# Attention layer on one core: weights loaded from ScalarE's queue, x first on SyncE's, masks and layer 2's weights made behind batch 0's ranks

## The chip, the cores and the metric

One core of one Trainium2 chip runs the kernel. The time is the device time of one launch in microseconds, all loads and stores included; of several runs the median counts. A core has five engines, each with its own stream of instructions: TensorE (PE) multiplies, VectorE (DVE) and ScalarE (ACT) work on tiles, GpSimd (POOL) issues the transfers that go by lists of rows, and SyncE (SP) issues the others. They wait for one another by semaphores only.

## The reference

For each of 16 batches of 1024 nodes with 256 features (`x`), two attention layers follow one another, both behind a dense layer:

```python
out = relu(x @ mlp1_w + mlp1_b); residual = out          # 1024 x 512
h = relu(out) @ W_fc                                     # 512 x 512
e = leaky_relu(h @ a_fc[:F] + (h @ a_fc[F:]).T, 0.2)     # 1024 x 1024
out = elu(elu(softmax(e, axis=2) @ h)) + residual        # layer 1: no mask
out = relu(out @ mlp2_w + mlp2_b); residual = out        # 1024 x 256
...                                                      # layer 2: the same with W_hand, a_hand,
e = where(adj > 0, e, -9e15)                             # and with the mask adj (1024 x 1024)
out = relu(elu(elu(softmax(e, axis=2) @ h)) + residual)
result = layernorm(x + out)
```

## The kernel before

The 1024 nodes of a batch are eight tiles of 128 (`NT`), or four of 256 (`NQ`). Layer 1 has no mask, and the kernel computes its softmax without the 1024 x 1024 matrix: it ranks the nodes of a batch by their second logit (`rank`, `places`: the list `idx1`), writes the rows of `h` to memory in that order (`scatter`, GpSimd), reads them back sorted (`load_sorted`, SyncE), forms sums from both ends (`v_parts`, `u_low` on VectorE, `u_high` on ScalarE, `sums_u`, `sums_v` on TensorE), stores these as a table and gathers two rows for each node (`gather`, GpSimd). Layer 2 makes the whole matrix, with the mask `noD` (1 where there is no edge).

Every engine runs a function `body(i)` for i from -4 to 15. In it stand, written out by hand, the steps of up to four batches in different stages: batch i + 4 with its first two tiles of layer 1's dense part, batch i + 3 with the rest of it, its projections, ranks, scatter and sums, batch i + 2 between the gather and layer 2's projections, batch i + 1 with layer 2's attention and the norm. A step of a batch that is not there is left out, so that body(-4) is only the start of batch 0. An engine does its steps in exactly this order; a step that waits holds up all behind it.

What the change touches:

- **The loads at the start**, all on SyncE's queue: `w1` (`w1f`), the biases (`b1c`, `b2c`), `af` broadcast to all partitions (`afs`, in `o2f`), `W_fc` (`wfs`, in `rows`), ahead of body(-4) (L272 to L276). Body(-4) then loads three tiles of `x` (`load_x`, L194; the third waits for the first to be used). Behind body(-4) come layer 2's `ah`, `w2`, `wh`, two zero rows of the table, and the eight pieces of the adjacency matrix (`adjs`, L288), which lie until then in tiles that later stages use (`xm`, `g2row`, `vb`, `got`). The fourth tile of `x` follows in body(-3).
- **The preparation on VectorE.** Ahead of body(-4) it waits for `wf` and `af`, forms `W_fc @ a_fc` (`attention_columns`, L940, eight passes with `above` as a scratch row) and splits the weights into a high and a low part (`split`, L932, L934). Then body(-4) evacuates the first two tiles of layer 1's dense part (`o1_evac`, L605; ScalarE does the other half, L979) and makes their low parts (`o1_low`, L596). Behind body(-4) stand the split of `w2`, the columns of layer 2 and the eight masks (L957 to L966), and only behind these body(-3) with `o1_evac(0, 2)`.
- **ScalarE** begins with two waits (biases, constants) and then body(-4); its first activation (L979) brings in the table of functions that serves the whole program.
- **TensorE**: `mlp1(b, q, h)` (L315) is the dense part of tile q and half h, `proj1(b, t, a)` (L297 to L299) three matmuls for each of four slices. `proj1(0, 2, 1)` waits for VectorE's `o1_evac(0, 2)`. In a trace one float32 `mlp1` call shows as eight matmuls.

Of the kernel before, what the change touches and what calls it, by code (L numbers as in the profile page):

```python
# [17 lines left out]
P = 128  # L18
# [17 lines left out]
def gnn_layer_kernel(nc, xT, x, adj, adjT, w1, b1, w2, b2, wf, af, wh, ah, keep_dram, out):  # L36
# [20 lines left out]
    with ExitStack() as ctx:  # L57
# [87 lines left out]
        junkw = above[:, 0:H]  # L145
# [7 lines left out]
        def f(ap):  # L153
            return ap.bitcast(F32)
# [31 lines left out]
        def _(sp):  # L186
# [46 lines left out]

            def body(i):
# [4 lines left out]
                load_x(i + 3, 3)  # L239
                load_res(i + 1, 0)  # L240
# [31 lines left out]
            sp.dma_start(w1f[:, :, :], w1.rearrange("(k p) n -> p k n", p=P)).then_inc(S["ld_w0"], 16)  # L272
            sp.dma_start(b1c[:, :], b1).then_inc(S["ld_b"], 16)
            sp.dma_start(b2c[:, :], b2).then_inc(S["ld_b"], 16)
            sp.dma_start(flat(afs), af.partition_broadcast(P)).then_inc(S["ld_a"], 16)
            sp.dma_start(wfs, wf.rearrange("(k p) n -> p k n", p=P)).then_inc(S["ld_w1"], 16)  # L276
            for i in range(-4, B):
                body(i)
                if i == -4:
                    sp.dma_start(flat(ahs), ah.partition_broadcast(P)).then_inc(S["ld_ah"], 16)  # L280
                    w.wait_ge(S["wa_done"], 2 * KH)
                    sp.dma_start(w2s, w2.rearrange("(k p) n -> p k n", p=P)).then_inc(S["ld_w2"], 16)
                    sp.dma_start(whf[:, :, 0:O], wh.rearrange("(k p) n -> p k n", p=P)).then_inc(S["ld_w3"], 16)
                    w.wait_ge(S["zrow"], 1)
                    sp.dma_start(tab[0:1, 0:R], share[0:1, 0:R]).then_inc(S["st_zero"], 16)
                    sp.dma_start(tab[N:N + 1, R:2 * R], share[0:1, 0:R]).then_inc(S["st_zero"], 16)
                    for t in range(NT):
                        sp.dma_start(adjs[t], adj[t * P:(t + 1) * P, :]).then_inc(S["ld_adj"], 16)  # L288
# [303 lines left out]
        def _(dve):  # L592
# [210 lines left out]

            def body(i):
# [70 lines left out]
                places(i + 3)  # L875
                elu2(i + 1, 4)
# [54 lines left out]
            def split(hi, lo, src, parts):  # L931
                dve.tensor_copy(hi, src).then_inc(S["wh_done"], 1)  # L932
                w.wait_ge(S["wh_done"], parts)
                dve.tensor_tensor(lo, src, f(hi), ALU.subtract).then_inc(S["wl_done"], 1)  # L934

            def attention_columns(src, row, K, W, done):
                for k in range(K):
                    for a in range(2):
                        w.wait_ge(S["wa_done"], done)
                        dve.tensor_tensor_reduce(junkw[:, 0:W], src[:, k, :], row[:, a, :], 1.0, 0.0, ALU.mult,  # L940
                                                 ALU.add, wa[:, k, a:a + 1]).then_inc(S["wa_done"], 1)
                        done += 1
                w.wait_ge(S["wa_done"], done)

            w.wait_ge(S["ld_w1"], 16)
            w.wait_ge(S["ld_a"], 16)
            attention_columns(wfs, afs, KH, H, 0)
# [6 lines left out]
            for i in range(-4, B):  # L954
                body(i)
                if i == -4:
                    w.wait_ge(S["ld_w2"], 16)  # L957
                    split(w2h[:, :, :], w2l[:, :, :], w2s, 5)
                    w.wait_ge(S["ld_w3"], 16)
                    w.wait_ge(S["ld_ah"], 16)  # L960
                    attention_columns(whf[:, :, 0:O], ahs, KO, O, 2 * KH)
                    dve.tensor_copy(whf[:, :, O:C], wa[:, 0:KO, :]).then_inc(S["wl_done"], 1)
                    for t in range(NT):
                        w.wait_ge(S["ld_adj"], 16 * NT)
                        dve.tensor_scalar(noD[:, t, :], adjs[t], 0, None, ALU.is_le).then_inc(S["noD_done"], 1)
# [404 lines left out]
```

## Time and profile before

| | |
|---|---|
| median of 3 runs | 1987.82 us (1986.98 to 1988.26) |
| the profiled execution | 1987.56 us, its span 1985.8 us |
| busy share of the span | TensorE 93%, VectorE 79%, ScalarE 72%, GpSimd 19% |
| first projection matmul | 25.82 us |
| ranks of batch 0 done (`idx1`) | 79.51 us |
| first scatter of batch 0, last one's start | 80.60 us, 90.36 us |
| first matmul on sorted rows | 99.20 us |

A matmul's duration overlaps that of the next, so the pace is read from the starts. "Idle before <-releaser" tells how long an engine had stood still ahead of an instruction and whose semaphore came last.

### The profile page before, as it was taken

The page shows a single profiled execution, that of the slowest core. Times are in us where ns is not written, and L with a number is a line of the kernel's source. Part 1 is how long each engine was busy: PE and PEld are TensorE (multiplying, and loading weights), DVE is VectorE, ACT ScalarE, POOL GpSimd, SP SyncE. Part 2 cuts the span into 40 slices and gives each one's busy share as a digit, 9 for nine tenths or more (in the row PEclk, how much of TensorE's full clock was granted, in tenths as well). Part 3 has the DMA queues.
Part 4 walks back from the last instruction along what each step waited for, and adds up shares of the span by engine and source line. Part 5 has one row for each costly group of instructions (what it writes and reads, how often), then busy time and mean ns, then how long its engine had stood idle before and what let it go on. Part 6 is the DMA issues. An engine that isn't in the chain of part 4 may idle for free.

```text
span 1985.8 us, 37792 instructions
## 1 busy us (share of the span) xinstructions
PE 1849.9 (93%) x12736; PEld 1715.1 (86%) x12736; DVE 1567.7 (79%) x3435; ACT 1439.3 (72%) x2657; POOL 376.5 (19%) x442
## 2 busy tenths in 40 slices
PE   5697999999999999999999999999999999998865
PEld 4596999989898999989899998989999898987754
DVE  5264887979788897888889797888979788887855
ACT  1475777878787787878777787877777787776733
POOL 0111121122222112221211212121121212221100
PEclk8898999999999999999999999999999999988989
DMA  5262516153452615344251525435162543515201
GB/s 175 83 201 102 187 62 212 60 187 123 149 173 72 209 57 202 103 161 160 91 195 62 205 91 170 151 107 193 63 209 75 180 139 122 188 55 203 65 21 32
DMA packets 123331, 263.04 MB, mean 132 GB/s; under 512 B 13826, under 2 KB 30978, under 8 KB 123140
## 3 DMA queue, kind: packets, MB, share of 16 engines
q1 hardware_dynamic: 94468, 159.17, 23.8%
q0 software_dynamic: 28672, 101.47, 15.0%
q8 instruction: 103, 1.69, 0.4%
q14 instruction: 88, 0.72, 0.1%
HBM read 142.35 MB, written 118.23 MB: 131 GB/s over the span
## 4 chain that ended last, share of the span: by engine, by line
PE 55%; ACT 23%; issue 9%; DVE 8%; DMA 3%; POOL 1%; SPq 1%; ACTq 0%; POOLq 0%; DVEq 0%
PE pair L472 13%; PE pair L315 7%; PE pair L362 6%; PE pair L364 5%; PE pair L435 5%; PE pair L297 4%; PE pair L299 4%; PE pair L298 4%; PE pair L459 3%; ACT signs L1029 3%; ACT share L1067 2%; ACT eb L1132 2%; ACT share L1070 2%; ACT eb L1134 2%; DVE xb L596 2%
## 5 line engine op out<-in xcount | busy, mean ns | idle before, releaser
L472 PE MATMUL pair<-h,pt 128*128 128x256 f32 x2048 | 470.5, 383 | 0.0
L472 PEld LDWEIGHTS pair<-h,pt 128*128 128x128 f32 x2048 | 382.8, 192 | 50.3
L297 PE MATMUL pair<-wfh,o1h 128*128 128x258 f32 x1024 | 309.7, 302 | 8.9 <-DVE o1f L605 8.3
L298 PE MATMUL pair<-wfl,o1h 128*128 128x258 f32 x1024 | 290.6, 284 | 0.0
L299 PE MATMUL pair<-wfh,o1l 128*128 128x258 f32 x1024 | 290.0, 283 | 0.0
L315 PE MATMUL pair<-xf,w1f 128*128 128x256 f32 x1024 | 251.1, 390 | 15.6 <-DMA xf<-in_xT 12.9
L1284 POOL DMA_INDIRECT got<-sums,idx x128 | 148.1, 1157 | 513.1 <-DMA sums<-share 289.3
L315 PEld LDWEIGHTS pair<-xf,w1f 128*128 128x128 f32 x1024 | 188.9, 194 | 38.1 <-issue 16.3
L297 PEld LDWEIGHTS pair<-wfh,o1h 128*128 128x128 f32 x1024 | 194.1, 190 | 12.7 <-issue 9.8
L1115 ACT ACTIVATE xm<-xm,mn 128x1024 f32<-128x1024 f32 x128 | 146.7, 1146 | 72.8 <-DVE mn L753 72.8
L298 PEld LDWEIGHTS pair<-wfl,o1h 128*128 128x128 f32 x1024 | 195.1, 191 | 1.6
L459 PE MATMUL pair<-ident,xm 128*128 128x128 f32 x1024 | 161.5, 282 | 36.1 <-ACT pt L1123 21.0
L299 PEld LDWEIGHTS pair<-wfh,o1l 128*128 128x128 f32 x1024 | 195.0, 190 | 0.0
L750 DVE SCALAR_TENSOR_TENSOR xm<-g2row,g1s 128x1024 f32<-128x1024 f32 x128 | 164.7, 1287 | 29.4 <-ACT g2row L1108 26.7
L1292 POOL TENSOR_TENSOR rst<-bmv,epsc 128x2 f32<-128x2 f32 x64 | 19.3, 301 | 787.1 <-DVE bmv L793 688.6
L459 PEld LDWEIGHTS pair<-ident,xm 128*128 128x128 f32 x1024 | 122.2, 144 | 51.5 <-ACT pt L1123 25.6
L1271 POOL DMA_INDIRECT sorted_rows<-rows,idx x128 | 139.8, 1092 | 134.4 <-DVE idx L660 98.9
L753 DVE CUSTOM_DVE_ANT_0 xm<-xm,noD 128x1024 f32<-128x1024 f32 x128 | 156.8, 1225 | 4.4
L762 DVE COPY pt<-pair 128x512 f32<-128x512 f32 x128 | 87.8, 686 | 87.9 <-PE pair L459 87.7
L1132 ACT ACTIVATE eb<-pair,one,rz 128x256 f32<-128x256 f32 x128 | 72.0, 563 | 110.2 <-PE pair L472 90.5
L1029 ACT ACTIVATE signs<-share,fc 128x1024 int8<-128x1024 f32 x128 | 146.9, 1148 | 6.1
L297 PE MATMUL pair<-xb,w2h 128*128 128x256 f32 x512 | 150.7, 294 | 0.5 <-DVE xb L596 0.5
(132 smaller groups left out, 4641.8 us busy)
## 6 DMA issues: line engine op xcount, KB each, us to landing
sums<-share SPq DMA_DIRECT2D x256, 258.0 KB, 2.2
rows<-sorted_rows SPq DMA_DIRECT2D x128, 258.0 KB, 3.9
xf<-in_xT SPq DMA_DIRECT2D x64, 256.0 KB, 3.5
vb<-in_x SPq DMA_DIRECT2D x64, 256.0 KB, 3.1
out<-vb SPq DMA_DIRECT2D x64, 256.0 KB, 2.4
sorted_rows<-rows,idx POOLq DMA_INDIRECT x128, 2.8
got<-sums,idx POOLq DMA_INDIRECT x128, 5.1
got<-in_adj SPq DMA_DIRECT2D x3, 512.0 KB, 10.9
```

Source lines behind the costliest of these rows:

```text
L297: nc.tensor.matmul(dst, ah_, bh_, start=start, stop=False)
L298: nc.tensor.matmul(dst, ah_, bl_, start=False, stop=False)
L299: return nc.tensor.matmul(dst, al_, bh_, start=False, stop=stop)
L315: mm = nc.tensor.matmul(bank[h][:, (m % 2) * Q:(m % 2 + 1) * Q], w1f[:, k, c], xf[:, q % 2, k, :], start=k == 0, stop=k == KF - 1)
L459: mm = nc.tensor.transpose(bank[6][:, c * P:(c + 1) * P], xm[:, t % 2, n * P:(n + 1) * P], ident[:, :])
L472: mm = nc.tensor.matmul(bank[7][:, 0:O], pt[:, s, (c % 4) * P:(c % 4 + 1) * P], h2[:, c, 0:O], start=c == 0, stop=c == NT - 1)
L750: dve.scalar_tensor_tensor(y, g2row[:, 0, :], g1s[:, t:t + 1], g2row[:, 1, :], ALU.add, ALU.min)\
L753: dve.tensor_tensor_reduce(y, y, noD[:, t, :], GROW, 3e38, ALU.add, ALU.min, mn[:, t:t + 1])\
L1029: act.activation(signs[:, :], f2row, ACT.Sign, bias=fc[:, 0, t:t + 1], accum_out=sg[:, t:t + 1])\
L1115: act.activation(a, a, ACT.Exp, bias=mn[:, c], scale=-1.0, accum_out=zs[:, t, 0:1]).then_inc(S["p_exp"], 1)
L1271: pool.indirect_dma_start(rows_d, bass.IndirectOffsetOnAxis(ap=idx1[:, t:t + 1], axis=0), rows[:, t, :], None).then_inc(S[f"st_row{t}"], 16)
L1284: pool.indirect_dma_start(got[:, n % SG, :], None, tab, bass.IndirectOffsetOnAxis(ap=idx2[:, t:t + 1], axis=0))\
```

## The change

- The five loads of weights and biases go from SyncE to ScalarE, in the order `w1`, `wf`, `af`, `b1`, `b2`, ahead of its first waits.
- SyncE begins with `x`. The loads of layer 2 and of the adjacency matrix (`late_loads`) stand behind the fourth tile of `x`, in body(-3).
- VectorE's work for layer 2 (`late_weights`: the split of `w2`, four passes for the columns, a copy, eight masks) stands behind `places(0)` in body(-3). As a scratch row it uses `qb` (float32) in place of `above` (bfloat16), which TensorE still reads there.
- ScalarE does an exponential of one element behind its loads, which brings the table in ahead of the first tile.

```diff
+            def late_loads(b):
+                if b != 0:
+                    return
+                sp.dma_start(flat(ahs), ah.partition_broadcast(P)).then_inc(S["ld_ah"], 16)
+                w.wait_ge(S["wa_done"], 2 * KH)
+                sp.dma_start(w2s, w2.rearrange("(k p) n -> p k n", p=P)).then_inc(S["ld_w2"], 16)
...
+                for t in range(NT):
+                    sp.dma_start(adjs[t], adj[t * P:(t + 1) * P, :]).then_inc(S["ld_adj"], 16)
...
                 load_x(i + 3, 3)
+                late_loads(i + 3)
                 load_res(i + 1, 0)
...
-            sp.dma_start(w1f[:, :, :], w1.rearrange("(k p) n -> p k n", p=P)).then_inc(S["ld_w0"], 16)
-            sp.dma_start(b1c[:, :], b1).then_inc(S["ld_b"], 16)
-            sp.dma_start(b2c[:, :], b2).then_inc(S["ld_b"], 16)
-            sp.dma_start(flat(afs), af.partition_broadcast(P)).then_inc(S["ld_a"], 16)
-            sp.dma_start(wfs, wf.rearrange("(k p) n -> p k n", p=P)).then_inc(S["ld_w1"], 16)
             for i in range(-4, B):
                 body(i)
-                if i == -4:
...
+            def late_weights(b):
+                if b != 0:
+                    return
+                w.wait_ge(S["ld_w2"], 16)
+                split(w2h[:, :, :], w2l[:, :, :], w2s, 5)
+                w.wait_ge(S["ld_w3"], 16)
+                w.wait_ge(S["ld_ah"], 16)
+                attention_columns(whf[:, :, 0:O], ahs, KO, qb[:, 1, :], 2 * KH)
+                dve.tensor_copy(whf[:, :, O:C], wa[:, 0:KO, :]).then_inc(S["wl_done"], 1)
+                for t in range(NT):
+                    w.wait_ge(S["ld_adj"], 16 * NT)
+                    dve.tensor_scalar(noD[:, t, :], adjs[t], 0, None, ALU.is_le).then_inc(S["noD_done"], 1)
+                w.wait_ge(S["noD_done"], NT)
...
                 places(i + 3)
+                late_weights(i + 3)
                 elu2(i + 1, 4)
...
+            act.dma_start(w1f[:, :, :], w1.rearrange("(k p) n -> p k n", p=P)).then_inc(S["ld_w0"], 16)
+            act.dma_start(wfs, wf.rearrange("(k p) n -> p k n", p=P)).then_inc(S["ld_w1"], 16)
+            act.dma_start(flat(afs), af.partition_broadcast(P)).then_inc(S["ld_a"], 16)
+            act.dma_start(b1c[:, :], b1).then_inc(S["ld_b"], 16)
+            act.dma_start(b2c[:, :], b2).then_inc(S["ld_b"], 16)
+            w.wait_ge(S["consts"], 9)
+            act.activation(sg[:, 0:1], one1[:, :], ACT.Exp)
             w.wait_ge(S["ld_b"], 32)
-            w.wait_ge(S["consts"], 9)
```

How this stands in the engines' orders follows. A row is the line, the operation, what it writes and reads, and the shape; rows of one line that only follow one another are put together (x2). Line numbers of the changed kernel are its own.

SyncE's queue at the start of the program, before (`o2f<-in_af` is `af`, `rows<-in_wf` is `wf`, `xf` is `x`):

```order
L272 DMA w1f<-in_w 128x2x512
L273 DMA b1c<-in_b 128x4
L274 DMA b2c<-in_b 128x2
L275 DMA o2f<-in_af 128x1024
L276 DMA rows<-in_wf 128x4x512
L194 DMA xf<-in_xT 128x2x256 x3
L280 DMA o2f<-in_ah 128x512
L282 DMA o2f<-in_w 128x4x256
```

ScalarE's stream at the start, changed (L981 is the first tile's evacuation, L991 its cast):

```order
L1249 DMA w1f<-in_w 128x2x512
L1250 DMA rows<-in_wf 128x4x512
L1251 DMA o2f<-in_af 128x1024
L1252 DMA b1c<-in_b 128x4
L1253 DMA b2c<-in_b 128x2
L1255 ACT_TABLE_LOAD
L1255 ACTIVATE sg<-one 128x1
L981 ACTIVATE o1f<-pair,b1c 128x256 x2
```

The five loads have left SyncE, whose queue now begins with four tiles of `xf`; on ScalarE `wf` stands second, the biases last, and the table load ahead of the wait for the first tile.

VectorE behind the first two tiles of batch 0, before (`noD` are the masks, their inputs the tiles in which the adjacency matrix lies; L605 is `o1_evac(0, 2)`, L596 its low part):

```order
L962 COPY whf<-wa 128x2x2
L965 TENSOR_SCALAR noD<-xm 128x1024 x2
L965 TENSOR_SCALAR noD<-g2row 128x1024 x2
L965 TENSOR_SCALAR noD<-vb 128x1024
L965 TENSOR_SCALAR noD<-got 128x1024 x3
L605 TENSOR_SCALAR o1f<-pair,b1c 128x256 x2
L596 TENSOR_TENSOR o1l<-o1f,o1h 128x1024
```

VectorE behind the ranks of batch 0, changed: the beginning of the moved run (`idx<-rks,pair` is `idx1`) ...

```order
L658 TENSOR_TENSOR idx<-rks,pair 128x8
L803 CAST w2h<-o2f 128x1024
L805 TENSOR_TENSOR w2l<-o2f,w2h 128x1024
L811 ISA qb,wa<-whf,o2f 128x256
L811 ISA wa 128x1
```

... and its end, up to `starts` (`idx<-sg`; L603 and L594 are `o1_evac(1, 0)` and `o1_low(1, 0)`):

```order
L824 COPY whf<-wa 128x2x2
L827 TENSOR_SCALAR noD<-xm 128x1024 x2
L827 TENSOR_SCALAR noD<-g2row 128x1024 x2
L827 TENSOR_SCALAR noD<-vb 128x1024
L827 TENSOR_SCALAR noD<-got 128x1024 x3
L603 TENSOR_SCALAR o1f<-pair,b1c 128x256 x2
L594 TENSOR_TENSOR o1l<-o1f,o1h 128x1024
L665 TENSOR_SCALAR idx<-sg 128x8
```

The run no longer stands ahead of `o1_evac(0, 2)`, which now follows the first two tiles at once; it stands between `idx1` and batch 1's first tile, and so ahead of `starts` too.

## Rows read from the trace of the kernel before

**Rows 1.** The page: busy time, share of the span, instructions of the engine.

```profile
PE 1849.9 (93%) x12736; PEld 1715.1 (86%) x12736; DVE 1567.7 (79%) x3435; ACT 1439.3 (72%) x2657; POOL 376.5 (19%) x442
```

**Rows 2.** Timeline, 0 to 26 us: start, us, engine, line, operation, [idle before <-releaser].

```profile
2.74 0.43 SPq L276 DMA_DIRECT2D rows<-in_wf  x1
...
12.14 0.69 DVE L940 CUSTOM_DVE_ANT_0 above<-rows,o2f 128x512 bf16<-128x512 f32 x1 [8.10 <-DMA rows<-in_wf]
...
12.87 8.10 PE L315 MATMUL pair<-xf,w1f 128*128 128x256 f32 x24 [12.87 <-DMA xf<-in_xT]
...
16.73 1.28 ACT L979 ACT_TABLE_LOAD   x1 [16.73 <-PE pair L315]
...
22.43 0.88 DVE L605 TENSOR_SCALAR o1f<-pair,b1c 128x256 f32<-128x256 f32 x2
...
23.45 1.97 PE L315 MATMUL pair<-xf,w1f 128*128 128x256 f32 x8 [2.48 <-DVE o1f L605]
...
25.82 0.36 PE L297 MATMUL pair<-wfh,o1h 128*128 128x258 f32 x1 [0.40 <-DVE o1l L596]
```

**Rows 3.** Windows of 0.5 us: length, busy by engine, clock, DMA share, GB/s.

```profile
5.50:6.00 0.50, 0.00 (x0) 0.00 (x0) 0.00 (x0) 0.00 (x0) 0.00 (x0) 1.00 0.19 70
...
9.00:9.50 0.50, 0.00 (x0) 0.00 (x0) 0.00 (x0) 0.00 (x0) 0.00 (x0) 1.00 1.01 383
```

**Rows 4.** Timeline, 28 to 51 us, the projections of batch 0.

```profile
28.84 0.69 DVE L932 CAST w2h<-o2f 128x1024 fp32r<-128x1024 f32 x1
...
35.23 0.28 PE L298 MATMUL pair<-wfl,o1h 128*128 128x258 f32 x1
...
36.43 0.28 PE L299 MATMUL pair<-wfh,o1l 128*128 128x258 f32 x1
...
38.56 1.30 DVE L965 TENSOR_SCALAR noD<-xm 128x1024 uint8<-128x1024 int32 x2 [5.82 <-DMA got<-in_adj]
...
43.50 0.88 DVE L605 TENSOR_SCALAR o1f<-pair,b1c 128x256 f32<-128x256 f32 x2
...
44.52 0.55 PE L297 MATMUL pair<-wfh,o1h 128*128 128x258 f32 x1 [7.82 <-DVE o1f L605]
...
50.84 3.61 PE L315 MATMUL pair<-xf,w1f 128*128 128x256 f32 x16
```

**Rows 5.** Windows of 2 us: the granted clock (PEclk, third from the end).

```profile
44.00:46.00 2.00, 1.48 (x7) 1.51 (x8) 0.79 (x2) 1.06 (x1) 0.00 (x0) 0.50 0.00 0
```

**Rows 6.** Timeline, 71 to 100 us, ranks and scatter of batch 0.

```profile
71.92 3.76 PE L315 MATMUL pair<-xf,w1f 128*128 128x256 f32 x8
...
79.51 0.16 DVE L660 TENSOR_TENSOR idx<-rks,pair 128x8 uint32<-128x8 f32 x1
...
80.60 1.31 POOL L1271 DMA_INDIRECT sorted_rows<-rows,idx  x1 [12.97 <-DVE idx L660]
...
82.21 1.52 POOL L1271 DMA_INDIRECT sorted_rows<-rows,idx  x1 [0.30 <-issue]
...
87.53 0.17 DVE L667 TENSOR_SCALAR idx<-sg 128x8 uint32<-128x8 f32 x1 [4.64 <-ACT signs L1029]
...
90.36 0.96 POOL L1271 DMA_INDIRECT sorted_rows<-rows,idx  x1 [0.30 <-issue]
...
97.20 0.49 DVE L685 TENSOR_SCALAR xb<-rows 128x516 fp32r<-128x516 f32 x1 [9.50 <-DMA rows<-sorted_rows]
...
99.20 0.58 PE L362 MATMUL pair<-xb,m_le 128*128 128x258 f32 x1 [14.54 <-DVE xb L673]
```

**Rows 7.** Timeline around 402 us, first scatter of a later batch.

```profile
401.75 2.26 POOL L1271 DMA_INDIRECT sorted_rows<-rows,idx  x1 [5.01 <-DVE idx L660]
...
402.97 1.22 DVE L753 CUSTOM_DVE_ANT_0 xm<-xm,noD 128x1024 f32<-128x1024 f32 x1
```

**Rows 8.** Windows from one batch's first scatter to the next; sum of thirteen.

```profile
1204.46:1319.95 115.49, 113.92 (x799) 106.00 (x798) 96.58 (x212) 89.54 (x166) 23.54 (x27) 1.00 0.41 137
...
sum 1489.93, PE 1469.73 PEld 1373.49 DVE 1254.50 ACT 1163.16 POOL 306.65; mean PE 113.06 PEld 105.65 DVE 96.50 ACT 89.47 POOL 23.59
```

More of the change, by code:

```diff
@@ L270, in body @@
                 store_u(i + 3, 6)
-            sp.dma_start(w1f[:, :, :], w1.rearrange("(k p) n -> p k n", p=P)).then_inc(S["ld_w0"], 16)
-            sp.dma_start(b1c[:, :], b1).then_inc(S["ld_b"], 16)
-            sp.dma_start(b2c[:, :], b2).then_inc(S["ld_b"], 16)
-            sp.dma_start(flat(afs), af.partition_broadcast(P)).then_inc(S["ld_a"], 16)
-            sp.dma_start(wfs, wf.rearrange("(k p) n -> p k n", p=P)).then_inc(S["ld_w1"], 16)
             for i in range(-4, B):
                 body(i)
-                if i == -4:
[L280 to L288, printed above, removed]
             for c in range(2):
@@ L802, in norm_out, with split, attention_columns @@
                         .then_inc(S["o_done"], 1)
+            def split(hi, lo, src, parts):
+                dve.tensor_copy(hi, src).then_inc(S["wh_done"], 1)
+                w.wait_ge(S["wh_done"], parts)
+                dve.tensor_tensor(lo, src, f(hi), ALU.subtract).then_inc(S["wl_done"], 1)
+            def attention_columns(src, row, K, junk, done):
+                for k in range(K):
+                    for a in range(2):
+                        w.wait_ge(S["wa_done"], done)
+                        dve.tensor_tensor_reduce(junk, src[:, k, :], row[:, a, :], 1.0, 0.0, ALU.mult,
+                                                 ALU.add, wa[:, k, a:a + 1]).then_inc(S["wa_done"], 1)
+                        done += 1
+                w.wait_ge(S["wa_done"], done)
+            def late_weights(b):
[11 more added lines that the diff above has]
+                w.wait_ge(S["noD_done"], NT)
             def body(i):
@@ L929, in _ @@
             w.wait_ge(S["base0"], NT)
[L931 to L943, printed above, removed]
             w.wait_ge(S["ld_w1"], 16)
             w.wait_ge(S["ld_a"], 16)
-            attention_columns(wfs, afs, KH, H, 0)
+            attention_columns(wfs, afs, KH, above[:, 0:H], 0)
             split(wfh[:, :, 0:O], wfl[:, :, 0:O], wfs[:, :, 0:O], 1)
@@ L955, in _ @@
                 body(i)
[L956 to L965, printed above, removed]
-                    w.wait_ge(S["noD_done"], NT)
         @block.scalar
```

5 lines of the change are left out of this document (4 added, 1 removed).

## Prediction

> **What bounds the kernel now.** I read the page first: TensorE is busy for 93% of the span [rows 1], so in the long run of batches there is nothing for this change to win, and it touches nothing there. The question is how much of the rest lies in the first 100 us. The timeline of the start comes next. VectorE waits for the weights `wf` until 12.14, prepares them until 22.43, evacuates layer 1's first tile there, and the first projection matmul starts at 25.82 [rows 2]. So it is the landing of `wf` and `af`, then VectorE, that sets the start; TensorE's first work at 12.87 and ScalarE's table load at 16.73 are early enough. The third view is the timeline of batch 0's projections. There TensorE stands still for 7.82 us until 44.52: it waits for VectorE's evacuation of tile 2 (43.50), and VectorE could not make it because it was waiting in its own order for the adjacency matrix (5.82 us, until 38.56) and then made the masks [rows 4]. From 46 on TensorE is busy again without a gap up to the ranks. Last comes the stretch behind the ranks: `idx1` is ready at 79.51, eight scatters of GpSimd run from 80.60 to 91.32, and VectorE is idle for 9.50 us until the sorted rows are back at 97.20 [rows 6]. Into this second gap the change puts the work that made the first one.
>
> **The masks taken out of the projections.** Matmuls of a projection follow one another every 0.12 us at full clock (ten steps from 35.23 to 36.43) [rows 4]. The 36 that begin at 44.52 need until 50.84, 6.32 us in place of 36 x 0.12 = 4.32: after its idle time TensorE runs with a granted clock of 0.50, the 1.2 GHz level [rows 4, 5]. Without the wait they would begin at 36.43 + 0.12 = 36.55 and, at full clock, end at 40.87. VectorE's tile 2 is no obstacle: the matmuls that feed it stand ahead of those at 35.23 in TensorE's order, and the evacuation of 0.88 [rows 2] with its hand-over ends by about 36.4. This part gains 50.84 - 40.87 = **9.97 us**. What is late next would be `x` of tile 3, needed at about 41. Before, it was issued behind the eight adjacency loads; now it goes ahead of them, so I charge nothing. The adjacency itself (issued some 5 us later than before, landed by about 43 if it takes as long) is wanted only at 79.5; layer 1's `x` of batch 1 is queued behind it and wanted past 60.
>
> **The masks put behind the ranks.** VectorE's moved run is 38.56 - 5.82 - 28.84 = 3.90 us for layer 2's weights and 43.50 - 38.56 = 4.94 us for the masks, 8.84 us together [rows 4]. Queued behind it are tile 0's evacuation of batch 1, for which ScalarE's cast and, behind that cast, its last four sign passes wait, and then `starts` on VectorE, at 87.53 before. All of this moves by 8.84, `starts` to 96.4, still ahead of the sorted rows at 97.20 [rows 6]: 0.8 us to spare. On TensorE the second half of batch 1's tile 1 and its first projection wait too, but its next work is at 99.20 and it was idle for 14.54 us [rows 6]; they fit even at half clock (3.76 for eight matmuls [rows 6]). Price 0 as long as the run is no longer than about 9.6 us; every microsecond above goes on the chain.
>
> **What the run does to the scatters.** They are on the chain, and VectorE will now be busy beside all of them. A quiet scatter takes 0.96 and follows the one before after 0.30; the first two took 1.31 and 1.52 while VectorE worked [rows 6], so 0.91 us is lost already. Beside VectorE's long passes with two inputs a scatter has taken 2.26 [rows 7], 1.30 more than quiet. No scatter in the trace overlaps a cast or a mask. From below: those cost nothing and the 0.91 is gone, a gain of 0.9. From above: every scatter that starts within the 8.84 us takes 2.26 + 0.30, which is the first 3.1 of them (88.5 less 80.60, by 2.56) and leaves 4.9 at 1.26, an end 3.1 us later than now. I take **+1.3 us**: a mask has one input and takes 4.94 / 8 = 0.62 us, so it is nearer to the rows of 1.31 and 1.52 than to 2.26, and five scatters at the mean of these, 1.42 + 0.30, with three quiet ones end 1.3 us later.
>
> **The start.** Two edits pull against each other. First the loads. `wf` goes out second instead of fifth (2.74 before [rows 2], so about 1.4 us earlier), and nothing stands ahead of it but `w1` and, on the other queue, two tiles of `x`. But `af` is now behind `wf`, and VectorE needs both. Before, the transfers crawled in between, 70 GB/s against 383 later [rows 3], when the two small biases and the broadcast `af` were under way. If the biases did that, VectorE starts up to 2.6 us earlier (1.4 of issue, and some 1.2 of the crawl); if `af` did, its crawl now comes last, with nothing beside it, and VectorE starts when all 2.6 MB are in, about 0.8 us later than 12.14. I take 0.9 us earlier.
>
> The Trainium skill, DMA: Bandwidth & Descriptors, section "Issuing engines are not separate DMA queues", says that transfers issued by different engines run on the same DMA engines, so that a second issuer saves issue time only. By that rule the gain here would be the issue time at most, and the sum would differ by less than a microsecond; no row shows two issuers of such loads.
>
> Second, TensorE's clock. Before, it idled for 2.48 us ahead of the eight matmuls at 23.45, and they ran at full clock (1.97 us) [rows 2]. Now the three calls ahead of them are done early: `x` and `w1` come first, the biases at about 12, so the third call ends near 15 and TensorE then idles for some 7 us, as it did ahead of 44.52, where it came back at half clock [rows 4, 5]. Eight cold matmuls take 3.76 [rows 6] instead of 1.97, 1.8 us more, of which 0.40 was slack [rows 2]; with the first few cold projection matmuls the loss is 1.7 us. The start as a whole is **0.8 us later** (1.7 - 0.9; ends: 0.9 us earlier, 2.5 us later). The early table load and the dummy exponential save 1.28 us of ScalarE ahead of the third call [rows 2], which waits for nobody now: 0. Five issues on ScalarE (0.43 each on SyncE [rows 2]; if 1 us each, still 5 us) fall into time in which it had nothing to do until 16.73. The scratch row in float32 and in another tile leaves four passes as they are, inside the run: 0.
>
> **Sum.** The profiled execution took 1987.56 (span 1985.8), 0.26 below the median of 1987.82. 1987.56 - 9.97 + 1.3 + 0.8 = 1979.7; the shift reaches the end since TensorE is without gaps behind it. Ends: 1987.56 - 9.97 - 0.9 - 0.9 = 1975.8 and 1987.56 - 9.97 + 3.1 + 2.5 = 1983.2.
>
> **Rivals.**
> *A, the scatters stand still for the whole run.* If VectorE's passes, one behind the other without a pause, keep GpSimd from its descriptors, the first scatter ends its wait only at 79.7 + 8.84 = 88.5, and eight at 1.26, the last without its 0.30, end at 98.3 instead of 91.3: +7.0 in place of +1.3, 1985.4. For it: the 1.52 and 2.26. Against it: the 2.26 ended at 404.01, before VectorE's pass of 402.97 did (404.19) [rows 7], so a scatter does come through. Chance 0.10.
> The Trainium skill, SBUF — State Buffer, section "SBUF: two separate sides", calls the ports that VectorE and GpSimd share an exclusive lock: the one that comes second is blocked for the whole instruction of the other. By that rule each scatter waits for single passes, which are 0.4 to 1.3 us long here, or for all of them if it loses every time; the trace agrees that scatters stretch beside VectorE's work, [rows 6, 7].
> *B, the start is won.* TensorE keeps its full clock ahead of the first projections, or `wf` and `af` land 2.6 us earlier, and the scatters' old loss goes: 1987.56 - 9.97 - 2.6 - 0.9 = 1974.1, or 1975 to 1977 with part of it. Against it: the 7.82 us idle and the clock of 0.50 behind it [rows 4, 5]. Chance 0.13.
> *C, the change doesn't do what it says.* The moved run is on the chain in full, since `starts` or the sign passes end late: 9.97 - 8.84 is left, less 0.8 for the start: 1987.2. For it: only 0.8 us to spare. Against it: an overrun costs only what exceeds it. Chance 0.04.
> *D, slower.* The batches settle in another rhythm, since batch 1's first tiles now come late against batch 0. From scatter to scatter a batch takes 1489.93 / 13 = 114.6 us on average, but one took 115.49 [rows 8]. If that became the rule, 14 turns x 0.9 = 12 us are lost, 1992; it decides from 7.9 / 14 = 0.56 us per turn. Against it: orders are fixed on each engine, and the long turns are single. Chance 0.04.
>
> **How the numbers follow.** Forecast 0.69, at **1979.7 us**, its own range 1975.8 to 1983.2. The range for 8 in 10 leaves out D, C, the upper half of A and the far end of B: 1975.0 to 1985.5. Within 0.2% (about 4 us, what a measurement of this kernel can tell from no change) means 1983.8 to 1991.8. Faster: the forecast (0.69, of it 0.02 lost to the edge) and B (0.13), with a little of A: 0.82. Same: A, C and the edge, 0.14. Slower: D, 0.04.
>
> **What would show it.** Right: TensorE without an idle time of over 2 us between the first projection and the ranks, VectorE's casts and masks between `idx1` and `starts`, scatters that end 11 to 15 us after `idx1` (11.8 before), first projection matmul between 25 and 28 us with a slow clock ahead of it. Wrong: a first scatter of many microseconds (A), a first projection before 24 us (B), VectorE's `xb` passes with no wait for `rows` in front (C), or more than 115 us from scatter to scatter later on (D). I would also be wrong if tile 3's `x` or batch 1's `x` landed too late.

## The result, and the profile after

The changed kernel takes 1979.51 us (median of six runs, 1977.06 to 1981.36), beside 1987.67 us for the kernel before on the same chip: a ratio of 0.9963, 95% interval 0.9953 to 0.9973, some 8 us faster. The profiled execution took 1981.36 us, with a span of 1979.6; it is the slowest of the six, which matters only at the very end of the account below.

TensorE's busy share, on the page of the changed kernel:

```profile
PE 1853.1 (94%) x12736; PEld 1717.1 (87%) x12736; DVE 1568.1 (79%) x3435; ACT 1438.8 (73%) x2658; POOL 376.5 (19%) x442
```

The timeline of the changed kernel's start and projections (columns as in [rows 2]):

```profile
1.25 0.49 ACTq L1250 DMA_DIRECT2D rows<-in_wf  x1
...
3.70 1.28 ACT L1255 ACT_TABLE_LOAD   x1 [3.70 <-issue]
...
5.84 8.39 PE L313 MATMUL pair<-xf,w1f 128*128 128x256 f32 x24 [5.84 <-DMA xf<-in_xT]
...
10.63 0.69 DVE L811 CUSTOM_DVE_ANT_0 above<-rows,o2f 128x512 bf16<-128x512 f32 x1 [6.59 <-DMA o2f<-in_af]
...
21.94 3.73 PE L313 MATMUL pair<-xf,w1f 128*128 128x256 f32 x8 [7.71 <-DVE o1f L603]
...
25.13 0.66 PE L295 MATMUL pair<-wfh,o1h 128*128 128x258 f32 x1
...
31.26 3.61 PE L313 MATMUL pair<-xf,w1f 128*128 128x256 f32 x16
...
40.46 3.62 PE L313 MATMUL pair<-xf,w1f 128*128 128x256 f32 x16
```

VectorE begins its weights at 10.63 instead of 12.14, and now it is `af` that lands last, not `wf`. TensorE is done with its first three calls early, then stands still for 7.71 us, and its fourth call takes 3.73 us instead of 1.97. The first projection starts 0.69 us earlier than in [rows 2]. The large step is the last line: tile 3's call, at 50.84 in [rows 4], starts at 40.46, 10.38 us earlier, and no wait stands between it and 25.13: the 7.82 us of [rows 4] are gone. Tile 2's call, the line above it (31.66 before), is only 0.40 earlier.

Windows of the changed kernel (columns as in [rows 3]; the granted clock is the third number from the end):

```profile
7.00:8.00 1.00, 1.00 (x4) 0.82 (x3) 0.00 (x0) 0.00 (x0) 0.00 (x0) 1.00 1.07 384
...
22.00:24.00 2.00, 2.00 (x5) 1.64 (x6) 1.03 (x1) 1.67 (x3) 0.00 (x0) 0.50 0.00 0
```

The loads run at 384 GB/s where they crawled at 70 before [rows 3], and the clock is at its lower level, 0.50, while the fourth call runs. Behind the ranks the timeline of the changed kernel reads:

```profile
69.46 0.16 DVE L658 TENSOR_TENSOR idx<-rks,pair 128x8 uint32<-128x8 f32 x1
...
70.26 1.23 DVE L805 TENSOR_TENSOR w2l<-o2f,w2h 128x1024 fp32r<-128x1024 f32 x1
...
70.55 2.11 POOL L1279 DMA_INDIRECT sorted_rows<-rows,idx  x1 [13.30 <-DVE idx L658]
...
71.40 0.42 DVE L811 CUSTOM_DVE_ANT_0 qb<-whf,o2f 128x256 f32<-128x256 f32 x1
...
72.96 1.18 POOL L1279 DMA_INDIRECT sorted_rows<-rows,idx  x1 [0.30 <-issue]
...
74.45 1.01 POOL L1279 DMA_INDIRECT sorted_rows<-rows,idx  x1 [0.30 <-issue]
...
76.47 2.12 DVE L827 TENSOR_SCALAR noD<-got 128x1024 uint8<-128x1024 int32 x3
...
80.71 1.23 DVE L594 TENSOR_TENSOR o1l<-o1f,o1h 128x1024 fp32r<-128x1024 f32 x1 [1.20 <-ACT o1h L991]
...
80.99 1.78 POOL L1279 DMA_INDIRECT sorted_rows<-rows,idx  x1 [0.30 <-issue]
...
86.56 0.17 DVE L665 TENSOR_SCALAR idx<-sg 128x8 uint32<-128x8 f32 x1 [4.63 <-ACT signs L1031]
...
89.01 0.49 DVE L683 TENSOR_SCALAR xb<-rows 128x516 fp32r<-128x516 f32 x1 [2.27 <-DMA rows<-sorted_rows]
...
91.01 0.58 PE L360 MATMUL pair<-xb,m_le 128*128 128x258 f32 x1 [6.04 <-DVE xb L671]
```

VectorE's moved run lasts from 69.54 to 78.63, 9.09 us, and it is hidden: `starts` is written at 86.56, and what VectorE then waits for are still the sorted rows, until 89.01. Compared with [rows 6] the index list is 10.05 us earlier, the first pass over the sorted rows (`xb`) only 8.19, since the scatters take longer: 19.55 us from list to `xb` instead of 17.69. The first gather of batch 0, at 124.38 before, starts at 116.81, 7.57 us earlier. From there the lead is carried through the batches and drifts a little (the maximum of the last one is taken at 1754.61 instead of 1763.52, 8.91 us earlier). In the last 200 us, where in both kernels TensorE has gaps and its clock falls again, the profiled execution gave 2.7 us of it back: 6.2 us are left at the end of the span. What took them was not tried. The median keeps 8.2.

### The profile page after: what moved, and what is told of

Same layout as the page of the kernel before. It is cut to its first block, busy times and chain, and to the rows that moved or that the text cites. A ratio compares the mean times of both kernels' runs of the same rounds, so it can differ in the third digit from the quotient of the medians.

```text
span 1979.6 us, 37793 instructions
## 1 busy us (share of the span) xinstructions
PE 1853.1 (94%) x12736; PEld 1717.1 (87%) x12736; DVE 1568.1 (79%) x3435; ACT 1438.8 (73%) x2658; POOL 376.5 (19%) x442
## 4 chain that ended last, share of the span: by engine, by line
PE 56%; ACT 24%; issue 8%; DVE 8%; DMA 2%; POOL 1%; ACTq 0%; SPq 0%; POOLq 0%; DVEq 0%
PE pair L470 14%; PE pair L313 7%; PE pair L360 6%; PE pair L362 5%; PE pair L433 5%; PE pair L295 4%; PE pair L297 4%; PE pair L296 4%; PE pair L457 3%; ACT signs L1031 3%; ACT share L1069 2%; ACT eb L1134 2%; ACT share L1072 2%; ACT eb L1136 2%; DVE xb L594 2%
## 5 line engine op out<-in xcount | busy, mean ns | idle before, releaser
L748 DVE SCALAR_TENSOR_TENSOR xm<-g2row,g1s 128x1024 f32<-128x1024 f32 x128 | 164.6, 1286 | 29.2 <-ACT g2row L1110 26.4
L457 PEld LDWEIGHTS pair<-ident,xm 128*128 128x128 f32 x1024 | 121.6, 143 | 51.6 <-ACT pt L1125 26.8
L751 DVE CUSTOM_DVE_ANT_0 xm<-xm,noD 128x1024 f32<-128x1024 f32 x128 | 156.8, 1225 | 4.4
```

What stands on the lines that cost most here:

```text
L457: mm = nc.tensor.transpose(bank[6][:, c * P:(c + 1) * P], xm[:, t % 2, n * P:(n + 1) * P], ident[:, :])
L748: dve.scalar_tensor_tensor(y, g2row[:, 0, :], g1s[:, t:t + 1], g2row[:, 1, :], ALU.add, ALU.min)\
L751: dve.tensor_tensor_reduce(y, y, noD[:, t, :], GROW, 3e38, ALU.add, ALU.min, mn[:, t:t + 1])\
```

## Experiments

All of these ran beside the kernel before on the same chip; its medians there were 1986.2 (e1 to e4), 1986.4 (e5 to e8) and 1985.5 (e9). The theory going in: the gain is the wait taken out of the projections, the start wins and loses little, and the scatters pay for the passes of VectorE that lie beside them. Rivals: the masks slow the scatters as much, or the start does more than it seems. Only one of the kernels below, the combined one with shorter fillers, has an interval of its ratio that lies clear of the changed kernel's (0.9953 to 0.9973). For the others the traces carry the reading, not the times.

### The moved masks and weights alone, with the old start

Against the changed kernel, the five first loads go back to SyncE's queue, ahead of `x`, in their old order, and the early exponential goes out:

```diff
-            act.dma_start(w1f[:, :, :], w1.rearrange("(k p) n -> p k n", p=P)).then_inc(S["ld_w0"], 16)
...
-            act.activation(sg[:, 0:1], one1[:, :], ACT.Exp)
...
+            sp.dma_start(w1f[:, :, :], w1.rearrange("(k p) n -> p k n", p=P)).then_inc(S["ld_w0"], 16)
...
             for i in range(-4, B):
                 body(i)
```

> The masks and layer 2's weights stay behind the ranks, the start is the old one (weights and biases on SyncE ahead of x, no early exponential). My theory: nearly all of the gain is the wait taken out of the projections, and the new start nets only some 0.4 us, since the 1.5 us that VectorE wins are paid for by TensorE's clock. Then VectorE's weights begin at 12.1 again, the eight matmuls ahead of the first projection take 2.0 us (full clock), the first projection starts at 25.8, the columns of batch 0 come at 56.6 (66.55 before, 56.16 changed), and the time is 1979 to 1981. Rival: the new start carries a good part of the gain; then the time is 1983 or more.

Measured: 1978.85 us (1978.09 to 1980.67), ratio 0.9963 (0.9949 to 0.9977). The first projection starts at 25.83, as before the change, and tile 3's call at 40.96: 9.88 us earlier than in [rows 4], where the prediction had 9.97. `xb` is at 89.09 and the gather at 116.65, the same as with the whole change. So the new start, 0.7 us earlier at the first projection, adds nothing that the times show once the masks are moved. Two steps of the expectation failed: VectorE's weights begin at 11.52, not at 12.1, though the loads ahead of them stand in their old order, and the fourth call, behind 2.70 us of idle time, takes 3.35 us instead of 2.0, with a clock of 0.50 from 24 to 25 us. The same loads can thus land some 0.6 us apart.

### The new start alone, with the masks in their old place

The reverse, against the kernel before:

```diff
-            sp.dma_start(w1f[:, :, :], w1.rearrange("(k p) n -> p k n", p=P)).then_inc(S["ld_w0"], 16)
...
+            act.dma_start(w1f[:, :, :], w1.rearrange("(k p) n -> p k n", p=P)).then_inc(S["ld_w0"], 16)
...
+            act.activation(sg[:, 0:1], one1[:, :], ACT.Exp)
```

> The new start (weights and biases on ScalarE, x first, early exponential) with the masks and layer 2's loads where they were. My theory: VectorE's weights begin at 10.6; the adjacency lands some 3.5 us earlier than before because SyncE gets to it earlier, the masks end at about 40 instead of 43.5, and about 3.5 us of TensorE's 7.8 us of idle time are gone: 1983 to 1985. The two edits then do not add up, 8 us together, since both shorten the same wait. Rival: the start alone is worth nothing while the masks stand in the projections, 1987 to 1988.

Measured: 1979.52 us (1979.47 to 1980.17), ratio 0.9966 (0.9951 to 0.998). That was a miss: the half of the change that was to give nothing, or to cost something, gives all of it as well. Its timeline shows how:

```profile
16.64 0.39 SPq L277 DMA_DIRECT2D o2f<-in_w  x1
...
18.31 0.84 SPq L283 DMA_DIRECT2D xm<-in_adj  x2
...
32.89 1.29 DVE L960 TENSOR_SCALAR noD<-xm 128x1024 uint8<-128x1024 int32 x2
...
38.85 0.36 PE L292 MATMUL pair<-wfh,o1h 128*128 128x258 f32 x1 [1.71 <-DVE o1f L600]
...
43.22 2.97 PE L310 MATMUL pair<-xf,w1f 128*128 128x256 f32 x13
```

The adjacency is issued at 18.31 instead of 22.15, and the first mask runs at 32.89 instead of 38.56 [rows 4]. In the kernel before, SyncE held the loads of layer 2 and the adjacency back until its third tile of `x` was issued at 19.75, and that had to wait until TensorE had read the first. With `x` and `w1` in first, TensorE begins at 5.89 and the third tile is out by 12.25. What holds the queue next is the load of `w2` (the first line above): it waits until VectorE has made layer 1's columns, at 16.61 (17.98 before), so the 3.84 us owe something to the earlier weights too. How much each gives was not tried apart. VectorE now goes from layer 2's columns straight into the masks; the wait of 5.82 us for the adjacency [rows 4] is gone. TensorE's gap of 7.82 us [rows 4] is 1.71 here. Tile 2's last 36 matmuls start 5.67 us earlier, and with a granted clock of 1.00 from 38 to 44 us they need 4.37 us to tile 3's call instead of 6.32, so that this call, at 43.22, is 7.62 us earlier. The masks still stand in the projections, but the wait ahead of them is gone. The scatters stay as in [rows 6], so `xb` (88.78) and the gather (116.22) are where the whole change has them. The two halves don't add: each takes away the same wait, the one with 9.9 us less a toll of 1.6 to 1.9 behind the ranks, the other with 7.6 us and no toll.

### The masks alone behind the ranks, layer 2's weights early

```diff
                 heads(i + 1, 0)
                 p_copy(i + 1, 0)
+                second_weights(i + 3)
                 o1_evac(i + 3, 2)
...
+                second_loads(i + 3)
                 load_x(i + 3, 3)
                 late_loads(i + 3)
```

The two new functions hold the lines for `w2`, `wh` and `ah`, cut out of `late_weights` and `late_loads`.

> As the changed kernel, but layer 2's weights (cast, split, four two-input passes, copy) are made ahead of the evacuation of tile 2, where VectorE idles for 5.9 us, and their loads go out ahead of x's fourth tile; only the eight masks stand behind the ranks. My theory: the scatters lose their time to passes with two inputs, the masks cost them 0.05 us each. Then the first scatter takes about 1.0 instead of 2.11, one scatter still meets the low part of batch 1's first tile and takes 1.5 to 1.9, the eight end 11.2 us after they begin instead of 12.2, and the sorted rows reach VectorE 1 us earlier after idx1 (18.5 instead of 19.55 us). Total 1 us less than the changed kernel. Rival: any of VectorE's work slows the scatters alike; then the scatters beside masks take 1.4 and nothing is won.

Measured: 1977.28 us (1974.7 to 1978.33), ratio 0.9948 (0.9932 to 0.9965). Its timeline:

```profile
68.82 0.16 DVE L663 TENSOR_TENSOR idx<-rks,pair 128x8 uint32<-128x8 f32 x1
...
69.91 1.61 POOL L1289 DMA_INDIRECT sorted_rows<-rows,idx  x1 [13.12 <-DVE idx L663]
...
71.82 1.01 POOL L1289 DMA_INDIRECT sorted_rows<-rows,idx  x1 [0.30 <-issue]
...
76.03 1.23 DVE L599 TENSOR_TENSOR o1l<-o1f,o1h 128x1024 fp32r<-128x1024 f32 x1 [1.21 <-ACT o1h L1001]
...
76.97 1.12 POOL L1289 DMA_INDIRECT sorted_rows<-rows,idx  x1 [0.30 <-issue]
...
86.52 0.49 DVE L688 TENSOR_SCALAR xb<-rows 128x516 fp32r<-128x516 f32 x1 [4.46 <-DMA rows<-sorted_rows]
```

The masks run from 68.90 to 73.9 without a pause, and a scatter in the midst of them takes 1.01 us, 0.05 more than a quiet one. `xb` comes 17.70 us after the index list, as before the change (17.69), where the whole change needed 19.55. So most of what stretched the scatters was the rest of the run. The masks are not free for all of them: the first scatter takes 1.61 us with nothing but masks beside it, where 1.0 was expected and 1.31 was measured before [rows 6]. The cause of that stays open.

### TensorE kept busy ahead of the first projection

```diff
+                if b == 0 and q == 1 and h == 1:
+                    for _ in range(15):
+                        nc.tensor.matmul(bank[7][:, 0:Q], w1f[:, 0, 0:P], xf[:, 1, 0, :], start=True, stop=True)
```

> As the changed kernel, with fifteen matmuls whose result nobody reads in TensorE's idle time ahead of the fourth call of layer 1 (14.2 to 21.9 us). They are extra work, the output is unchanged. My theory: the clock stays at full, the eight matmuls of that call take 2.0 instead of 3.73 us, and the first projection starts at about 24.4 (low part of the first tile ready at 24.2) instead of 25.13: 0.7 us, no more, since VectorE is next. Rival: the clock had nothing to do with it, the call takes 3.7 again.

Measured: 1976.86 us (1972.84 to 1978.09), ratio 0.9951 (0.9934 to 0.9967). The added matmuls (30 rows, two to each) and the fourth call in the timeline, and a window over the end of them:

```profile
13.39 6.64 PE L306 MATMUL pair<-xf,w1f 128*128 128x256 f32 x30
...
21.64 2.00 PE L316 MATMUL pair<-xf,w1f 128*128 128x256 f32 x8 [1.61 <-DVE o1f L606]
...
24.10 0.36 PE L295 MATMUL pair<-wfh,o1h 128*128 128x258 f32 x1 [0.46 <-DVE o1l L597]
```

```profile
18.00:22.00 4.00, 2.39 (x12) 1.78 (x11) 3.45 (x9) 0.32 (x1) 0.00 (x0) 1.00 0.00 0
```

With an idle time of 1.61 us instead of 7.71 the clock is still full and the fourth call takes 2.00 us instead of 3.73. The first projection starts 1.03 us earlier, of which 0.2 is an earlier landing of the loads. The slow clock at the start is thus shown, at a price of some 0.8 us at the first projection and 1.1 by tile 2's call (29.92 instead of 31.26, less the 0.2); the prediction had put 1.7 on it. The gather is at 113.47, 3.34 us ahead of the change, but 1.9 us of that arise behind the index list (45.47 us from list to gather instead of 47.35), where the added matmuls do not act. So neither the gather nor the median is the price of the clock.

### `wf` and `af` ahead of `w1`

```diff
+            act.dma_start(wfs, wf.rearrange("(k p) n -> p k n", p=P)).then_inc(S["ld_w1"], 16)
+            act.dma_start(flat(afs), af.partition_broadcast(P)).then_inc(S["ld_a"], 16)
             act.dma_start(w1f[:, :, :], w1.rearrange("(k p) n -> p k n", p=P)).then_inc(S["ld_w0"], 16)
-            act.dma_start(wfs, wf.rearrange("(k p) n -> p k n", p=P)).then_inc(S["ld_w1"], 16)
-            act.dma_start(flat(afs), af.partition_broadcast(P)).then_inc(S["ld_a"], 16)
```

> The changed kernel with ScalarE's first loads in another order: wf (1024 KB) first, af next, w1 (512 KB) behind them. Theory (VectorE's weights are what the first projection waits for, and TensorE's fourth call of the first product is cold only because it stands idle while they are made): wf and af land 1.3 us or more earlier, VectorE's weights begin at about 9 us instead of 10.63, the first call of TensorE starts about 3 us later than 5.84, the idle gap ahead of the fourth call shrinks from 7.71 us to about 3 us, the call takes 2.0 to 3.4 us instead of 3.73, the first projection starts at 22.5 to 24 instead of 25.13, and the median is 1 to 3 us below the changed kernel's 1979.5. Rival (w1 is as late as wf was, and TensorE or the transfers set the start): the first projection stays at 25 us, and the median within 1 us of 1979.5.

Measured: 1976.6 us (1974.94 to 1979.82), ratio 0.9949 (0.9936 to 0.9963).

```profile
8.78 0.69 DVE L811 CUSTOM_DVE_ANT_0 above<-rows,o2f 128x512 bf16<-128x512 f32 x1 [4.74 <-DMA o2f<-in_af]
...
10.74 7.01 PE L313 MATMUL pair<-xf,w1f 128*128 128x256 f32 x24 [10.74 <-DMA w1f<-in_w]
...
20.09 3.10 PE L313 MATMUL pair<-xf,w1f 128*128 128x256 f32 x8 [2.34 <-DVE o1f L603]
...
22.63 0.78 PE L295 MATMUL pair<-wfh,o1h 128*128 128x258 f32 x1
```

TensorE starts 4.9 us later, more than the 3 expected, and the first projection still 2.5 us earlier: TensorE's early start was of no use, VectorE's weights are what counts. The gather is at 113.81, 3.0 us ahead of the change.

### Both of these together

The kernel of e3 with the diff of e5, unchanged, on top of it.

> The loads in the order wf, af, w1, and layer 2's weights put back to their early place, with the masks alone behind the ranks (the two edits of the runs before, together). Theory (the two gains lie in different places, one ahead of the first projection and one between the ranks and the first sums, and add): the first projection at 22.5 to 24 us, xb 17.7 us after the index list as with the masks alone, gather of batch 0 at 111.5 to 113, median 1974.5 to 1976.5. Rival (early transfers of layer 2's weights take bandwidth or VectorE's time from the second o1 tile): first projection as with wf first, but the later columns lose it again, median 1977 to 1979.

Measured: 1976.2 us (1971.92 to 1978.46), ratio 0.9946 (0.9932 to 0.9959). In the trace the two gains nearly add: the first projection at 22.53, 17.09 us from the index list to `xb`, the gather at 111.47, 2.2 to 2.3 us ahead of either alone and 5.34 ahead of the change, where each alone gave 3.09 and 3.00. In the median they do not, which is 0.4 to 1.1 us below either; single runs of one kernel lie up to 6.5 us apart here, so this comparison can't settle it.

### TensorE kept busy behind the ranks too

Against the kernel of e3, in `mlp1`, `below` and `sums_u`:

```diff
+                idle = {(0, 1, 1): 15, (1, 1, 1): 30}.get((b, q, h), 0)
+                for _ in range(idle):
+                    nc.tensor.matmul(bank[7][:, 0:Q], w1f[:, 0, 0:P], w1f[:, 1, 0:Q], start=True, stop=True)
...
+                if b == 0 and t == 0:
+                    for _ in range(8):
...
+                if b == 0 and s == 0:
+                    for _ in range(20):
...
```

> The kernel with the masks alone behind the ranks, and TensorE given matmuls whose results nobody reads in four idle gaps of batch 0: 15 ahead of the fourth call of the first product, 8 ahead of the counts of ranks, 30 ahead of batch 1's fourth call and 20 ahead of the first sums. Theory (TensorE's halved clock costs time wherever TensorE sets the pace: the first projection and the first sums, which ran at a granted clock of 0.50 until about 97 us): the granted clock is 1.00 in 88 to 96 us, the first projection at about 24.0 instead of 24.87, the gather of batch 0 at 110.5 to 112 instead of 113.72, median 1973.5 to 1976. Rival (behind the ranks VectorE and the DMA set the pace of the sums, not TensorE): the clock is full there, but the sums still follow xb, the gather stays 27 us after xb, and the median is 1976 to 1977.5, what the first projection alone brings.

Measured: 1980.07 us (1976.82 to 1982.61), ratio 0.9966 (0.9955 to 0.9977). The median is 2.8 us above e3's, though the two intervals overlap. The clock is full, as both expected, but the last block stands in the way:

```profile
67.55 13.11 PE L311 MATMUL pair<-w1f 128*128 128x256 f32 x60
...
83.69 8.80 PE L382 MATMUL pair<-w1f 128*128 128x256 f32 x40
...
92.14 0.47 PE L371 MATMUL pair<-xb,m_le 128*128 128x258 f32 x1
```

`xb` began at 83.25, so the first sums could have started at 85.25 (2.0 us later, as in the others); they started at 92.14. One such matmul takes 0.44 us at full clock (60 rows, 30 matmuls, 13.11 us), so the twenty ahead of the first sums take 8.80. Yet the stretch ahead of it told something: from the first columns (55.07) to the index list (66.03) it took 10.96 us, where e3 took 13.12.

### The combined kernel with shorter fillers

Against the kernel of e6, in the same three functions:

```diff
+                if (b, q, h) == (1, 1, 1):
+                    for _ in range(9):
...
+                if b == 0 and t == 0:
+                    for _ in range(5):
...
+                if b == 0 and s == 0:
+                    for _ in range(14):
...
```

> The kernel that combines both (loads in the order wf, af, w1; masks alone behind the ranks), with matmuls whose results nobody reads in three idle gaps of batch 0, cut to the length of the gaps that the combined kernel's trace shows: 5 ahead of the counts of ranks (gap 2.58 us), 9 ahead of batch 1's fourth call (4.47 us), 14 ahead of the first sums (7.26 us), at the 0.44 us that one took in the run before. Theory (TensorE's halved clock costs time behind the ranks too, and the run before lost what it won only because its matmuls were 7 us too many ahead of the first sums): from the first columns to the index list 11 us instead of 13.5, the first sums right behind xb's columns, at full clock, the gather of batch 0 at 107.5 to 109.5 instead of 111.47, median 1971.5 to 1974.5. Rival (VectorE and the DMA set the pace there): the gather stays within 0.7 us of 111.47, median 1975.5 to 1977.

Measured: 1972.42 us (1971.58 to 1974.07), ratio 0.9939 (0.9925 to 0.9952), the fastest of all; its interval lies below that of the changed kernel. It overlaps e6's (0.9932 to 0.9959), so against e6 the trace decides. Two rows of its trace, and the call and the list of e6 beside them:

```profile
58.65 1.97 PE L321 MATMUL pair<-xf,w1f 128*128 128x256 f32 x8
...
64.26 0.16 DVE L672 TENSOR_TENSOR idx<-rks,pair 128x8 uint32<-128x8 f32 x1
...
83.36 0.39 PE L371 MATMUL pair<-xb,m_le 128*128 128x258 f32 x1 [2.87 <-DVE xb L685]
```

```profile
58.64 3.76 PE L318 MATMUL pair<-xf,w1f 128*128 128x256 f32 x8
...
66.73 0.16 DVE L663 TENSOR_TENSOR idx<-rks,pair 128x8 uint32<-128x8 f32 x1
```

Batch 1's first call sits between the counts of batch 0's ranks in TensorE's order. At 0.50 it takes 3.76 us, as in [rows 6], and the counts behind it wait; at full clock it takes 1.97. The index list comes 10.96 us after the first columns (53.30) instead of 13.46, and the gather at 108.23, 3.24 us ahead of e6. The last filler was too short this time: 2.87 us idle ahead of the first sums, and the clock averaged 0.76 in the 4 us from 82, so that part of the expectation failed.

### Without the early exponential

```diff
-            w.wait_ge(S["consts"], 9)
-            act.activation(sg[:, 0:1], one1[:, :], ACT.Exp)
             w.wait_ge(S["ld_b"], 32)
+            w.wait_ge(S["consts"], 9)
```

> The changed kernel without the early exponential, so that ScalarE loads its table behind the wait on the biases, at its first evacuation. Theory (the early load is worth nothing, since ScalarE's first evacuation at 10.82 us is far ahead of the o1 tile that waits for VectorE's weights until 21.88): the table load of 1.28 us moves to about 10.8 us, the first evacuation to about 12.1, the first projection stays at 25.1 and the median within 1 us of 1979.5. Rival (the later evacuation delays TensorE's first calls, and by them the first projection): the first projection 1.3 us later, the median 1 us or more above 1979.5.

Measured: 1979.44 us (1979.29 to 1980.48), ratio 0.9963 (0.995 to 0.9977). The load moves to ScalarE's first evacuation, a microsecond sooner than expected:

```profile
9.63 1.28 ACT L981 ACT_TABLE_LOAD   x1 [9.63 <-PE pair L313]
...
21.86 3.75 PE L313 MATMUL pair<-xf,w1f 128*128 128x256 f32 x8 [7.99 <-DVE o1f L603]
...
25.05 0.78 PE L295 MATMUL pair<-wfh,o1h 128*128 128x258 f32 x1
...
32.01 3.61 PE L313 MATMUL pair<-xf,w1f 128*128 128x256 f32 x16
```

The first projection is at 25.05 (25.13 with the early load). The early load of the table is worth nothing here: ScalarE waits for VectorE until 21.8 or 21.9 either way. Tile 2's call, the last line, is 0.75 us later than in the changed kernel, since the clock stays at 0.50 longer (0.67 on average from 26 to 28 us, where it is 1.00 there). The table need not be the reason: e2, which loads it early, has this call at 32.09 and 0.69 in the same window.

## Why the prediction came out

The total was 1979.7 predicted and 1979.51 measured. The main term was right in its mechanism and its size. That the total came so close is luck: the smaller steps were off and cancelled, and single runs of the changed kernel lie 4.3 us apart.

- **Masks out of the projections, -9.97 us.** Right: from tile 2's call to tile 3's it took 9.20 us (31.26 to 40.46) instead of 19.18 (31.66 to 50.84), 9.98 less, and the same 9.20 in e1. No new wait took the place; tile 3's `x` was in time.
- **The run behind the ranks, 8.84 us hidden.** Right: 9.09 us, and the wait for the sorted rows is still what ends last, by 2.27 us.
- **Scatters, +1.3 us.** The toll was 1.86 us, and the cause I gave it was wrong. I spread it over five scatters beside casts and masks. The change's rows show where it lies: the first scatter takes 2.11 (1.31 before) and the last 1.78 (0.96), while the second, 1.52 before, is down to 1.18. Four others, beside masks, add 0.05 each; together 1.5 us, and 0.4 more from the last scatter's end to `xb`. The slow ones overlap VectorE's passes with two inputs: the split of `w2`, the attention columns, and `o1l`, which the run pushed from the second scatter onto the last. That weights are dearer than masks e3 shows; that the two inputs are the reason is read from the rows, not tried by itself, and rows of later batches (below) show that it can't be the whole reason. Rival A (the scatters stand still for the whole run) is out.
- **The start, +0.8 us.** Too large, and in the profiled execution wrong in sign: 0.40 us earlier, by tile 2's call. The loads won 1.51 us, not 0.9; the 70 GB/s crawl is gone, though whether `af` or the biases made it was not tried apart. The cold clock cost 1.1 us here, not 1.7. It was there as forecast (7.71 us idle, then 0.50), but its larger part, 1.4 us for the fourth call, was made from durations, and a matmul's duration overlaps the next one's. From start to start the first projection follows the fourth call by 3.19 us where it was 2.37 [rows 2], 0.82 more, and tile 2's call follows the first projection by 6.13 where it was 5.84, 0.29 more. This second part differs from one execution to the next: e2 and e8 have the same start, and there it is 0.97 and 1.12, the clock costs 1.8 and 1.9 us, and tile 2's call comes 0.43 and 0.35 us later than before. So the sign of the start is not settled; that it is within half a microsecond of nothing is.
- **What I did not see.** The prediction took the start and the masks as terms of one sum. They share a wait: `x` first, with the weights early, also frees SyncE's queue, and with it the adjacency, 3.84 us earlier at the issue. With the masks moved nothing of that is left to win, so the sum of both stood, but the half that I priced at a loss would have given the whole gain by itself.
- **Ranks.** From the first columns to the list it took 13.30 us, 0.34 more than before, which I had at zero; the kernels without added matmuls there spread from 12.78 (e2) to 13.82 (e8). That this stretch could be shortened by 2.5 us at all, by TensorE's clock alone, I had not looked for.

The account, in shifts against the kernel before: first projection 0.69 us earlier, tile 2's call 0.40, tile 3's 10.38, columns (56.16) 10.39, index list 10.05, `xb` 8.19, gather 7.57. The prediction's terms up to there were 9.97 - 0.8 - 1.3 = 7.87. The last 0.6, from `xb` to the gather, is no more than that stretch varies between these kernels (26.8 to 27.8 us, e7 apart).

The Trainium skill, DMA: Bandwidth & Descriptors, section "Issuing engines are not separate DMA queues", says that a second issuing engine saves only the time of issuing. No run here shows that by itself. `wf` is issued 1.49 us earlier (1.25 instead of 2.74 [rows 2]) and VectorE starts 1.51 us earlier, but it now waits for `af`, which is issued only 0.49 us earlier (1.77 instead of 2.26), and the same loads in their old order began its work 0.62 us apart (12.14 before, 11.52 in e1). The order weighs more: e5, with the same issuer, begins VectorE's work another 1.85 us earlier.

The Trainium skill, SBUF — State Buffer, section "SBUF: two separate sides", has VectorE and GpSimd exclude each other from shared ports: whichever starts first holds them for its whole instruction, VectorE when it works in a 2-port mode or, against a GpSimd operation that reads SBUF, with two inputs from SBUF. The trace agrees in part. Three scatters that meet a pass with two inputs end 0.83 to 0.84 us after it (82.77 after 81.94, in e3 78.09 after 77.26, and 72.66 after the first attention column's 71.82), about what a quiet scatter takes in all. Later batches of the changed kernel show both sides:

```profile
277.92 1.34 DVE L748 SCALAR_TENSOR_TENSOR xm<-g2row,g1s 128x1024 f32<-128x1024 f32 x1
279.29 1.23 DVE L751 CUSTOM_DVE_ANT_0 xm<-xm,noD 128x1024 f32<-128x1024 f32 x1
```

```profile
278.00 1.20 POOL L1279 DMA_INDIRECT sorted_rows<-rows,idx  x1 [5.34 <-DVE idx L658]
279.50 1.85 POOL L1279 DMA_INDIRECT sorted_rows<-rows,idx  x1 [0.30 <-issue]
```

The second scatter starts within L751's pass and ends 0.83 us after it, as do the ten others of 1.85 us. The first starts 0.08 us behind the start of L748's pass, which reads two tiles too, and is done at 279.20, before the pass is (279.26); eleven more do the same. So two inputs do not by themselves keep a scatter out, and which passes do stays open. The masks, 1024 elements in some 0.65 us each, held scatters in their midst up by 0.05 us, but the first one in e3 took 1.61.

## What to carry to other kernels

When two edits each shorten the way to the same wait, price each alone and then together; here the cheaper one, which only moves and reorders the first loads, was enough. Work that moves beside GpSimd's indirect transfers should be priced by kind, from rows: here a scatter lost 0.05 us in the midst of the masks, and 0.8 to 0.9 us to some passes with two inputs. In the prologue, before the batches overlap, look at TensorE's granted clock behind every long gap and ask who waits for the first work after it.

## What the runs showed of the hardware that I had not expected

A scatter of GpSimd took 1.01 us in the midst of VectorE's back-to-back masks and 0.96 beside nothing, but 1.78 beside one pass of 1.23 us with two inputs, and 1.20 beside another with two inputs, of 1.34 us. TensorE came back at full clock from 1.31 and 1.61 us of idle time ahead of the fourth call (e6, e4) but from 2.34 the clock fell during the call (e5: 3.10 us for it, 0.69 granted over 20 to 22 us), as it did from 2.70 (e1: 3.35 us); and in the kernel before it came back at full clock from 2.48 [rows 2], so the gap just ahead does not decide it alone. And matmuls that nobody reads, put into three gaps of the first batch, are worth 3.24 us at its gather (e9 against e6).
